# Attention with projections and layer norm over 32 image areas: four unrolled engine programs become loops with register semaphore targets

## What was changed

The helper `turns`, which TensorE, VectorE, ScalarE and GpSimd call, no longer emits all 34 turns one after the other. Turns -1, 0, 31 and 32 are still emitted with constants. The 30 turns between become a hardware loop on each of these engines with 15 rounds, each round two turns (odd, then even). In them the pair is a register plus an offset, and every value waited for becomes an expression of that register (`Pair.at`, `Turn.filled`). The stream of SyncE, which issues all the DMAs, has its own unrolled loop and stays as it was.

```diff
 def turns(engine, emit):
-    for p in range(-1, PAIRS + 1):
-        emit(Turn(Pair(None, p), p % 2, turns_of(p)))
+    emit(Turn(Pair(None, -1), 1, (NEXT,)))
+    emit(Turn(Pair(None, 0), 0, (CUR, NEXT)))
+    with engine.Fori(0, PAIRS // 2 - 1) as i:
+        emit(Turn(Pair(i, 1), 1, (LAST, CUR, NEXT)))
+        emit(Turn(Pair(i, 2), 0, (LAST, CUR, NEXT)))
+    emit(Turn(Pair(None, PAIRS - 1), 1, (LAST, CUR)))
+    emit(Turn(Pair(None, PAIRS), 0, (LAST,)))
```

## The computation

```python
B, C, H, W = (8, 256, 64, 64); S = 2; A = 4; NH = 8; EPS = 1e-05
xa = x.reshape(b, c, S, ah, S, aw).transpose(0, 2, 4, 3, 5, 1).reshape(b, A, L, c)   # L = 1024
qkv = jnp.einsum('balc,adc->bald', xa, W_in) + b_in[None, :, None, :]
q, k, v = jnp.split(qkv, 3, axis=-1)          # each reshaped to (b, A, L, NH, 32)
scores = jnp.einsum('balhd,bamhd->bahlm', q * dh ** -0.5, k)
attn = jax.nn.softmax(scores, axis=-1)
o = jnp.einsum('bahlm,bamhd->balhd', attn, v).reshape(b, A, L, c)
o = jnp.einsum('balc,adc->bald', o, W_out) + b_out[None, :, None, :]
y = o + xa
mu = jnp.mean(y, axis=-1, keepdims=True)
var = jnp.mean((y - mu) ** 2, axis=-1, keepdims=True)
y = (y - mu) * jax.lax.rsqrt(var + EPS) * gamma + beta
```

## Where the time went without the edit

| | before |
|---|---|
| time, median of 3 runs | 4333.3 us (4325.38 to 4335.07) |
| profiled execution: time, span | 4335.07 us, 4333.3 us |
| instructions | 62126 |
| PE busy | 4151.4 us (96%), 23200 matmuls |
| PEld busy | 2364.7 us (55%) |
| DVE busy | 3227.3 us (74%) |
| ACT busy | 2692.4 us (62%) |
| POOL busy | 3664.7 us (85%) |
| mean granted TensorE clock | 0.987 |

### Profiler output for the unedited kernel

The page is one execution under the profiler, slowest core; times in us unless marked ns, Lnnn a source line. Parts: engine busy times, 40 slices in busy tenths (PEclk is TensorE's granted clock), DMA queues, the critical chain, the costliest instruction groups (busy, mean ns, idle before and its releaser), DMA issues.

```text
span 4333.3 us, 62126 instructions
## 1 busy us (share of the span) xinstructions
PE 4151.4 (96%) x23200; PEld 2364.7 (55%) x23200; DVE 3227.3 (74%) x3334; ACT 2692.4 (62%) x4837; POOL 3664.7 (85%) x1608
## 2 busy tenths in 40 slices
PE   6999999999999999999999999999999999999996
PEld 4555555555555555555555555555555555555542
DVE  6777777777777777777777777777777777777772
ACT  3666666666666666666666666666666666666653
POOL 1888888888888888888888888888888888888885
PEclk7999999999999999999999999999999999999997
DMA  5233233243333332343432332423433323333321
GB/s 164 58 90 86 53 93 94 70 97 77 78 93 84 78 90 59 83 95 82 98 72 69 93 93 69 98 61 78 107 79 87 89 56 87 93 74 93 79 50 39
DMA packets 173195, 356.54 MB, mean 82 GB/s; under 512 B 32992, under 2 KB 72032, under 8 KB 172896
## 3 DMA queue, kind: packets, MB, share of 16 engines
q1 hardware_dynamic: 172896, 352.58, 33.8%
HBM read 77.21 MB, written 38.27 MB: 27 GB/s over the span
## 4 chain that ended last, share of the span: by engine, by line
PE 72%; DVE 13%; DMA 6%; SPq 5%; issue 3%; ACT 0%; POOL 0%; POOLq 0%; ACTq 0%
PE ps_s L643 20%; PE ps_m L658 18%; PE ps_o L671 12%; DVE row_neg L609 9%; PE ps_x L734 7%; DMA q_stack<-max_lo 5%; PE ps_x L715 5%; PE ps_x L743 3%; PE ps_x L693 3%; PE ps_x L699 2%; DVE parts L526 2%; SPq L286 2%; PE ps_x L723 1%; SPq L285 1%; DVE y L535 1%
## 5 line engine op out<-in xcount | busy, mean ns | idle before, releaser
L411 POOL TENSOR_TENSOR sums<-sums,probs 128x1024 f32<-128x1024 f32 x1280 | 3005.4, 2385 | 0.8 <-ACT probs L489 0.8
L609 DVE TENSOR_REDUCE row_neg<-ps_m 128x1 f32<-128x1024 f32 x2048 | 2425.1, 1214 | 747.0 <-PE ps_m L658 743.8
L489 ACT ACTIVATE probs<-ps_s 128x512 f32<-128x512 f32 x4096 | 2282.2, 599 | 1118.5 <-PE ps_s L643 1107.6
L643 PE MATMUL ps_s<-q_stack,k_stack 98*128 98x512 f32 x4096 | 1593.5, 447 | 29.4 <-DMA q_stack<-max_lo 20.2
L658 PE MATMUL ps_m<-k_stack,q_stack 96*128 96x512 f32 x4096 | 1132.8, 397 | 23.0 <-DVE row_neg L609 22.9
L411 POOL TENSOR_TENSOR sums<-probs 128x1024 f32<-128x1024 f32 x256 | 606.9, 2388 | 625.5 <-ACT probs L489 625.5
L643 PEld LDWEIGHTS ps_s<-q_stack,k_stack 98*128 98x128 f32 x4096 | 729.5, 188 | 706.1 <-ACT probs L489 380.1
L671 PE MATMUL ps_o<-probs,v 128*32 128x512 f32 x8192 | 990.9, 601 | 0.0
L658 PEld LDWEIGHTS ps_m<-k_stack,q_stack 96*128 96x128 f32 x4096 | 768.3, 190 | 215.1 <-DVE row_neg L609 53.3
L671 PEld LDWEIGHTS ps_o<-probs,v 128*32 128x32 f32 x8192 | 214.4, 109 | 436.2 <-issue 384.9
L715 PE MATMUL ps_x<-attn,wo 128*128 128x512 f32 x512 | 265.0, 599 | 3.5 <-DVE attn L561 2.7
(11 more groups left out here) (86 smaller groups left out, 2062.7 us busy)
## 6 DMA issues: line engine op xcount, KB each, us to landing
q_stack<-parts SPq DMA_DIRECT2D x256, 256.0 KB, 4.1
k_stack<-parts SPq DMA_DIRECT2D x256, 256.0 KB, 4.4
scratch<-in_x SPq DMA_DIRECT2D x32, 1024.0 KB, 8.9
q_stack<-parts SPq DMA_DIRECT2D x256, 128.0 KB, 4.4
k_stack<-parts SPq DMA_DIRECT2D x256, 128.0 KB, 4.0
y<-in_x SPq DMA_DIRECT2D x32, 1024.0 KB, 5.0
scratch<-stat_q SPq DMA_DIRECT2D x256, 128.0 KB, 2.7
out_y<-y SPq DMA_DIRECT2D x32, 1024.0 KB, 10.8
```

Source lines behind the costliest of these rows:

```text
L411: pool.tensor_tensor(acc, first, probs[:, u % PRING, cols], ALU.add).then_inc(summed, 1)
L489: act.activation(probs[:, u % PRING, j * HALF:(j + 1) * HALF], ps_s[:, j % 2, :], ACT.Exp, scale=SCALE).then_inc(exp_done, 1)
L609: dve.tensor_reduce(row_neg[:, step % 2, c:c + 1], ps_m[:, c % 2, :], mybir.AxisListType.X, ALU.max, negate=True).then_inc(chunk_maxed, 1)
L643: pe.matmul(ps_s[:, j % 2, :], k_stack[0:ROWS, s // 2, j, t * P:(t + 1) * P], q_stack[0:ROWS, s // 2, s % 2, j, :], start=True, stop=True) ...
```

## A guess before measuring

The prediction took PE to bound the steady stretch. It added 12 us for late waits and 24 us for jumps back to 4333 us, summing to 4369 us, and forecast 4368 us, range 4328 to 4510.

## Timing with the edit

Run time went up by 2.9%.

The changed kernel takes 4459.8 us (median of 4 runs, 4454.4 to 4470.08), the one before 4334.18 us (4325.38 to 4340.37): a ratio of 1.0294, 95% interval 1.0268 to 1.0321. It is 126 us slower, the side that was forecast, but more than three times the forecast 35 us.

The account below looks back on a forecast made before the run.

Parts of the forecast that it names:

- the side that was forecast: Whole kernel: slower given chance 0.63, against 0.25 for the same and 0.12 for faster.
- PE bounds the stretch, so what costs must reach its stream: Steady stretch: PE busy 127.72 of 130 us, POOL next with 114.26 us, so the change must reach PE's stream to be seen.
- Each jump makes the sequencer read its instructions anew: Jump back of each round: instructions read anew on PE, which has almost no slack; 15 rounds, 24 us in all.
- at 1.6 us: Price of each round's instruction read, taken from a small transfer from issue to landing; 15 times gives 24 us.
- a changed amount of fetching would give nothing back: Instruction queues: they carry only 0.4% of the DMA share, so more or less fetching gives no time back.
- at a full clock throughout: PE in the steady stretch: 728 matmuls in 130 us, 0.18 us each at full granted clock.
- Register targets cost 12 us, through the waits of PE that end late: PE's 233 waits that already end late: one added register instruction each, 0.05 us, gives 12 us.
- two or three register instructions to a wait: PE's about 300 waits a turn: about 0.045 us per added instruction, 27 to 40 us of sequencer work, mostly hidden.
- If a wait costs 0.2 us, PE turns issue-bound: Score slot of 8 matmuls, 6 waits: 1.2 us beside dispatches within 1.9 us could give 4500 us or more.

## Looking back

### Why the prediction had the side right and the size wrong

**Main cause.** The change makes four engines jump back 14 times, and behind each jump TensorE loses 3.5 to 4.1 us standing idle until its next instructions have come, is held up once more eight matmuls later, and starts again at the 1.2 GHz level of its clock. That cost 7.5 us a jump, 105 us of 126. It is shown by the kernel with only a prefetch hint added, which took 4363 us in place of 4460 and had a gap at one jump of 14, and by the kernel with the same 30 turns in three rounds, which had 2 jumps, 2 gaps and 4371 us in its one run.

**"PE bounds the stretch, so what costs must reach its stream": right.** PE is busy 96% of the span before, and nearly every us in which it did not issue was paid. With the loop on TensorE alone the kernel took 4427 us against 4338; with TensorE unrolled and the other three looping it took 4395 us, and 41 of these 57 us more stand at the jumps, where ScalarE (2.45 us from its branch to its next instruction) holds back the exponentials that PE's scores need. The prediction priced TensorE's jump alone.

**"Each jump makes the sequencer read its instructions anew": right; "at 1.6 us": the step that failed.** The term was 15 times 1.6 us, 24 us, and measured 105 us for the 14 jumps that 15 rounds have. The price came from a 2 KB transfer. An instruction fetch of TensorE is 16 KB; at the jump read closely two of them start 0.6 and 0.9 us behind the branch, the later one ends 3.1 us behind it, and the sequencer goes on 4.7 us behind it (4.7 to 5.3 us over all 14). Matmuls already issued cover 1.6 us of that. The rest is the first gap, 3.7 us on average, 52 us in all; why 1.6 us or more pass between the landing and the next instruction stays open. A second gap (17 us in the 12 places where it was long) at the eighth matmul was not thought of. It stays with TensorE alone looping, and it ends 1.25 to 1.5 us after a third fetch has landed, at each of the 14 jumps. So a third fetch is its likely cause, read from this timing; no run changed that fetch alone. The prediction also read from the small share of the instruction queues (0.4%) that a changed amount of fetching would give nothing back; the share was 0.5% after the change, and what was paid was the time until a fetch had come, not its bytes. The Trainium skill, "Runtime: NRT & Kernel Launch", section "Instruction fetch mechanics", says that instructions are prefetched in order in 16 KiB blocks, and that a taken branch whose target isn't at hand forces a fetch before execution goes on. The trace agrees: TensorE's fetches are of 16384 bytes, they start after the branch, and ScalarE and VectorE need 3.4 and 3.1 us to go on while GpSimd, whose loop is the shortest, needs 0.25 us. With a body five times as long GpSimd needed 4.4 us.

**The clock was left out.** The prediction counted idle time only, at a full clock throughout (its terms add up to 4369 us; 4368 was forecast). An idle PE came back at half clock: the same four matmuls took 1.91 us behind the jump and 1.09 us ten us later. What is left of the 105 us beside the two gaps is 36 us, 2.6 us a jump, and this is put down to the clock by subtraction. It needs no jump: the unrolled kernel with a pause of PE alone fell to the same level behind all 14 pauses, and lost on average 9.8 us for each 7.65 us gap and 5.2 us for each 3.0 us gap. The Trainium skill, "TensorE: Matmul & The Clock Gate", section "Part 1: The HAM clock gate", describes these two states, an idle one at 1.2 and a busy one at 2.4 GHz. The trace agrees, with 0.50 and 1.00 as the only levels in it.

**"Register targets cost 12 us, through the waits of PE that end late": half right in size, wrong in place.** Outside the jumps the changed kernel loses 19 us, the one with the hint is 25 us over before. But TensorE's registers cost nothing visible: with the loop on TensorE alone the stretches between the jumps were not slower than before (14 us faster in an execution that was itself 12 us under the median). The prediction reckoned two or three register instructions to a wait, 600 to 900 on TensorE in a turn (one of the 34 steps of the program); the trace has 232 in a turn, for 307 waits. The late waits shrank (27.6 to 4.5 us on VectorE's `parts`). The loss is that of ScalarE's loop: with the hinted loop on ScalarE alone the kernel took 4367 us against 4336, PE's weight loads waited 436 us for exponentials in place of 380, and its score matmuls were busy for 1654 us in place of 1594. That the register arithmetic is what does it in that loop was not shown apart.

**"If a wait costs 0.2 us, PE turns issue-bound": did not happen.** With the jumps hinted the matmuls stay 0.23 us apart where they were before, and the time is 0.65% above. The measured 4460 us lies within the stated range of 4328 to 4510 us, but the upper part of that range was there for this case. That it held the result is luck: the jumps filled it.

### What to carry to other kernels

A hardware loop with a long body can cost the critical engine a fetch at every jump back. Here it was 3.7 us idle, and with a second gap and the half clock behind it 7.5 us. Count jumps, not instructions, and look for a wait on "issue" whose count is the number of rounds less one. If the loop has to stay: in this kernel a prefetch hint ahead of the jump gave back 101 of 126 us, and a body five times as long 93 us. An engine off the critical path can carry the loss too: its own jump, and what its loop adds ahead of its waits, show up as later data for the one that is critical.

### What the runs showed of the hardware that had not been expected

A pause of 3.0 us was enough for TensorE to come back at 1.2 GHz, 7 times of 7, and behind both lengths of pause the loss was on average the same 2.1 us more than the pause itself. Sixty or thirty semaphore instructions in a row started 0.151 us apart on TensorE's queue; the 0.076 us from which 4.6 us had been estimated is the step from one such instruction to the weight load behind it, and the few pairs of them in the unrolled kernel lay 0.125 us apart. Some 7000 register instructions on TensorE's queue (6300 more records in all) cost no time that could be seen, while the hinted loop on ScalarE, which is busy for 62% of the span, cost 0.65%.
